# Fifteen convolution taps per step as ScalarE products that accumulating DMAs add onto the sums, in a delta-rule attention kernel with new instruction orders

**Trace summary.** The page is one execution under the profiler, slowest core; times in us unless marked ns, Lnnn a source line. Parts: engine busy times, 40 slices in busy tenths (PEclk is TensorE's granted clock), DMA queues, the critical chain, the costliest instruction groups (busy, mean ns, idle before and its releaser), DMA issues. The chain is left out here.

```text
span 3695.8 us, 97209 instructions
## 1 busy us (share of the span) xinstructions
PE 3509.4 (95%) x37184; PEld 2598.4 (70%) x37184; DVE 3406.9 (92%) x8688; ACT 2603.2 (70%) x8696; POOL 289.8 (8%) x337
## 2 busy tenths in 40 slices
PE   6899999999999999999999999999999999999986
PEld 5677777767777777777777777777777777767764
DVE  7999999999999999999999999999999999999993
ACT  5676777666777667776767776667776677866673
POOL 0000000000000000000000000000000000000000
PEclk9999999999999999999999999999999999999988
DMA  4000000000000000000000000000000000000000
GB/s 155 2 18 19 19 10 16 13 19 19 17 9 18 13 19 19 13 13 13 19 19 19 11 14 13 19 19 17 9 18 13 19 19 13 13 13 19 13 7 6
DMA packets 29162, 68.11 MB, mean 18 GB/s; under 512 B 6828, under 2 KB 7340, under 8 KB 28440
## 3 DMA queue, kind: packets, MB, share of 16 engines
q1 hardware_dynamic: 19992, 45.10, 3.7%
q0 software_dynamic: 8704, 16.78, 3.2%
HBM read 45.09 MB, written 33.55 MB: 21 GB/s over the span
## 5 line engine op out<-in xcount | busy, mean ns | idle before, releaser
L1450 DVE SCALAR_TENSOR_TENSOR my<-vT,mw,my 128x256 f32<-128x256 f32 x5888 | 2430.5, 477 | 34.3 <-ACT my L1033 20.7
L626 PE MATMUL dense<-xsh,w 128*128 128x256 f32 x2048 | 484.7, 383 | 1.5
L626 PEld LDWEIGHTS dense<-xsh,w 128*128 128x128 f32 x2048 | 370.2, 191 | 70.4 <-ACT xr L1085 8.4
L420 PE MATMUL front<-xsh,wv 128*128 128x256 f32 x1024 | 245.2, 393 | 3.8 <-ACT xsh L791 3.1
L567 PE MATMUL dense<-xk,wfk 128*128 128x256 f32 x1024 | 242.7, 391 | 0.0
L604 PE MATMUL dense<-cm,ym 128*128 128x512 f32 x512 | 228.3, 599 | 14.8 <-ACT ym L1041 14.3
L659 PE MATMUL dense<-wo,ms 128*128 128x512 f32 x512 | 238.5, 609 | 2.0 <-ACT ms L1137 1.4
L420 PE MATMUL front<-xsh,wk 128*128 128x256 f32 x1024 | 238.3, 385 | 0.0
L579 PE MATMUL dense<-wr,xr 128*128 128x512 f32 x512 | 233.6, 599 | 0.0
L420 PE MATMUL front<-xsh,wq 128*128 128x256 f32 x1024 | 231.9, 379 | 0.0
L583 PE MATMUL dense<-wfv,ka 128*128 128x512 f32 x512 | 230.2, 592 | 0.0
(11 more groups left out here) (179 smaller groups left out, 6639.3 us busy)
## 6 DMA issues: line engine op xcount, KB each, us to landing
xa<-in_x SPq DMA_DIRECT2D x32, 512.0 KB, 3.8
out<-xb POOLq DMA_DIRECT2D x32, 512.0 KB, 6.1
w<-in_w SPq DMA_DIRECT2D x1, 2048.0 KB, 17.5
wv<-in_wv SPq DMA_DIRECT2D x1, 1024.0 KB, 6.7
wk<-in_wk SPq DMA_DIRECT2D x1, 1024.0 KB, 7.9
wq<-in_wq SPq DMA_DIRECT2D x1, 1024.0 KB, 8.5
wfk<-in_wfkT SPq DMA_DIRECT2D x1, 1024.0 KB, 7.4
wr<-in_wrT SPq DMA_DIRECT2D x1, 1024.0 KB, 9.6
```

The lines of the kernel that those rows point to most:

```text
L420: i = e.matmul(by_batch(front[pair % 2][:, c * W:(c + 1) * W]), wt[:, k, hs(c0 + c)], xsh[s % 2][:, k, :, 1:1 + P], start=(k == 0), stop=( ...
L626: e.matmul(by_batch(o), w1[:, k, hs(2 * pair + c)], xsh[s % 2][:, k, :, 1:1 + P], start=(k == 0), stop=False)
L1450: i = e.scalar_tensor_tensor(o, vT[s % 2][:, c, :, off:off + P], mw[:, col:col + 1], o, ALU.mult, ALU.add)
```

**Old kernel.**

| | before |
|---|---|
| median of 3 runs (range) | 3683.89 us (3681.42 to 3687.07) |
| the profiled execution's own time, its span | 3697.55 us, 3695.8 us |
| TensorE matmul busy | 3509.4 us, 95% |
| TensorE weight load busy | 2598.4 us, 70% |
| VectorE busy | 3406.9 us, 92% |
| ScalarE busy | 2603.2 us, 70% |
| GpSimd (POOL) busy | 289.8 us, 8% |
| mean granted TensorE clock | 0.979 |

**Computes.**

```python
def dwconv_causal(x_cl, w):
    k = w.shape[1]
    xp = jnp.pad(x_cl, ((0, 0), (0, 0), (k - 1, 0)))
    return jax.lax.conv_general_dilated(xp, w[:, None, :], (1,), 'VALID', dimension_numbers=('NCH', 'OIH', 'NCH'), feature_group_count=x_cl.shape[1])

def multiscale_conv(v, ms_w3, ms_w15, ms_w31, kernel_mix_w, channel_mixer_w):
    b, l, h, d = v.shape
    x = jnp.swapaxes(v.reshape(b, l, h * d), 1, 2)
    outs = [dwconv_causal(x, w) for w in (ms_w3, ms_w15, ms_w31)]
    y = jnp.concatenate(outs, axis=1)
    y = y.reshape(b, h, 3 * d, l).transpose(0, 3, 1, 2)
    y = y @ kernel_mix_w
    y = (y.reshape(b, l, h * d) @ channel_mixer_w).reshape(b, l, h, d)
    return y
...
logits = (hdn @ fusion_w2 + fusion_b2).reshape(b, L, h, 3)
wts = jax.nn.softmax(logits, -1)
o = wts[..., 0:1] * ms_out + wts[..., 1:2] * delta_out + wts[..., 2:3] * v_direct
```

**Patch.**

`LEAD` gives for each head how many leading taps of its three blocks VectorE no longer does: one for heads 0 and 1 (as before), two for head 2, five for head 3. For tap round r of a head, ScalarE multiplies the shifted v by the tap's weights into a new buffer `prod` (`multiply_taps`), and a DMA issued from POOL's queue adds `prod` onto `my` in SBUF (`add_taps`). There is one `prod`: ScalarE writes it again only after the DMA before has landed, and VectorE's first taps of the head wait for the head's last DMA. That is five rounds, or fifteen block taps, in a step. `lgT`, the transposed logits' copy, now lies in `hd[0]`, a part of `xr`. The orders of calls of POOL, TensorE, ScalarE and VectorE are new.

```diff
 SH = SK - 1
 VH = max(TAPS) - 1
 NF = 3 * H
+LEAD = (1, 1, 2, 5)
+ADDED = [sum(LEAD[:h]) - h for h in range(H + 1)]
...
 def tap_plan(h):
 
     blocks = [((3 * h + p) // CB, (3 * h + p) % CB) for p in range(3)]
-    return sorted((t, p, *blocks[p]) for p in range(3) for t in range(1, TAPS[blocks[p][0]]))
+    return sorted((t, p, *blocks[p]) for p in range(3) for t in range(LEAD[h], TAPS[blocks[p][0]]))
...
         ym = sb("ym", P, CB, W)
         ms = sb("ms", P, NB, D)
         xsum, xneg, xsq = sb("xsum", P, NB), sb("xneg", P, NB), sb("xsq", P, NB)
...
         bq, nk = sb("bq", P, NB, 2 * H), sb("nk", P, NB, H)
-        bqT, lgT = sb("bqT", P, W), sb("lgT", P, W)
+        bqT = sb("bqT", P, W)
         bt, gt, g = sb("bt", P, NB, H), sb("gt", P, NB, H), sb("g", P, NB, H)
...
 
 
...
         mix_mm, mix_done = signal("mix_mm", H), signal("mix_done", H)
         ms_mm, ms_copied, ms_done = signal("ms_mm", NB), signal("ms_copied", NB), signal("ms_done", NB)
 
...
         chain = Chain(semaphore("tap_chain"))
+
+        def adds_before(s, h, r):
+
+            return taps_added, 16 * (s * ADDED[H] + ADDED[h] + r)
 
...
 
+            def add_taps(s, h, r):
+                e.wait_ge(*tap_zero.upto(s, h))
+                e.wait_ge(*tap_products.upto(s, ADDED[h] + r))
+                e.dma_start(my[h % 2][:, :, :], prod[:, :, :], accum_op=ALU.add).then_inc(taps_added, 16)
+
             def add_out(s):
                 e.wait_ge(x_copied[s % 2], s // 2 * 16 + 16)
                 e.wait_ge(*xb_done.upto(s))
@@ -383,15 +397,20 @@
                 f, k, c = i < NS, 1 <= i <= NS, i >= 2
                 if f:
                     deviation(i)
+                if k:
+                    add_taps(i - 1, 2, 0)
+                    add_taps(i - 1, 3, 0)
+                    add_taps(i - 1, 3, 1)
                 if c:
                     invert_o(i - 2, 0)
-                if k:
+                    invert_o(i - 2, 1)
+                if k:
+                    add_taps(i - 1, 3, 2)
+                    add_taps(i - 1, 3, 3)
                     norms_q(i - 1)
-                if c:
-                    invert_o(i - 2, 1)
+                    norms_k(i - 1)
+                if c:
                     add_out(i - 2)
-                if k:
-                    norms_k(i - 1)
 
         def tensor_program(e):
             e.wait_ge(zeroed, N_ZEROED)
...
                 if c:
+                    turn_tokens(i - 2, 3)
+                    inverse_Z(i - 2, 5)
+                    ffn_key(i - 2, 0)
+                    half_W(i - 2)
+                    ffn_key(i - 2, 1)
                     half_X(i - 2)
+                    ffn_out(i - 2, 0)
+                    solve(i - 2, 1)
+                    key_state(i - 2, 0)
                     kernel_mix(i - 2, 2)
-                    key_state(i - 2, 0)
-                    ffn_out(i - 2, 1)
                     solve(i - 2, 0)
-                    solve(i - 2, 1)
+                if k:
+                    project(i - 1, 4)
+                if c:
                     outputs(i - 2, 0)
                     outputs(i - 2, 1)
-                if k:
-                    project(i - 1, 4)
-                if c:
+                    ffn_out(i - 2, 1)
                     state(i - 2, 0)
+                    kernel_mix(i - 2, 3)
                     state(i - 2, 1)
-                    kernel_mix(i - 2, 3)
                     channel_mix(i - 2, 0)
                     channel_mix(i - 2, 1)
                 if k:
...
-                    attend(i - 2, 1)
-                if k:
-                    inverse_W(i - 1, 4)
-                    ffn_key(i - 1, 0)
-                    turn_tokens(i - 1, 3)
-                    inverse_Z(i - 1, 4)
                 if f:
                     project(i, 3)
+                if c:
+                    turn_o(i - 2, 0)
+                if k:
+                    inverse_W(i - 1, 4)
+                if c:
+                    turn_o(i - 2, 1)
+                    attend(i - 2, 0)
+                if k:
+                    inverse_Z(i - 1, 4)
+                if c:
+                    attend(i - 2, 1)
                 if k:
                     inverse_W(i - 1, 5)
-                    ffn_key(i - 1, 1)
-                    inverse_Z(i - 1, 5)
-                    ffn_out(i - 1, 0)
-                    half_W(i - 1)
-                    key_state(i - 1, 1)
 
         def scalar_program(e):
             e.wait_ge(zeroed, N_ZEROED)
...
 
+            def multiply_taps(s, h, r):
+
+                if s or ADDED[h] or r:
+                    e.wait_ge(*adds_before(s, h, r))
+                for p in range(3):
+                    j, c = (3 * h + p) // CB, (3 * h + p) % CB
+                    off, col = VH - (TAPS[j] - 1) + r + 1, WOFF[j] + c * TAPS[j] + r + 1
+                    i = e.activation(by_batch(prod[:, p, :]), vT[s % 2][:, c, :, off:off + P], ACT.Copy, scale=mw[:, col:col + 1])
+                i.then_inc(tap_products.sem, 1)
+
             def copy_mix(s, h):
                 e.wait_ge(*mix_mm.upto(s, h))
                 if s and h == 0:
...
@@ -1240,44 +1258,62 @@
                     exp_logits(i - 2)
                 if k:
                     tanh_beta(i - 1)
-                    first_taps(i - 1, 2)
-                    scale_B(i - 1, 0)
-                if c:
-                    weigh_ms(i - 2, 0)
-                if k:
-                    copy_mix(i - 1, 0)
                 if f:
                     normalize(i, 0)
-                    normalize(i, 1)
-                if k:
+                if k:
+                    scale_B(i - 1, 0)
+                    first_taps(i - 1, 2)
                     scale_B(i - 1, 1)
                 if f:
+                    normalize(i, 1)
                     copy_xnT(i, 0)
+                if c:
+                    weigh_delta(i - 2, 0)
+                if k:
+                    copy_mix(i - 1, 0)
+                if c:
+                    weigh_ms(i - 2, 0)
+                if f:
                     copy_xnT(i, 1)
                 if c:
-                    weigh_delta(i - 2, 0)
+                    weigh_delta(i - 2, 1)
+                if k:
+                    multiply_taps(i - 1, 3, 0)
+                    first_taps(i - 1, 3)
+                if c:
                     weigh_v(i - 2, 0)
                     weigh_ms(i - 2, 1)
+                    weigh_v(i - 2, 1)
                     square_o(i - 2, 0)
-                if k:
-                    mix_half(i - 1)
-                if c:
-                    weigh_v(i - 2, 1)
-                    weigh_delta(i - 2, 1)
-                    normalize_o(i - 2, 0)
+                if f:
+                    take_raw_halo(i, 1)
+                if k:
+                    multiply_taps(i - 1, 3, 1)
                 if f:
                     copy_raw(i, 0)
-                if k:
-                    first_taps(i - 1, 3)
-                if c:
+                if c:
+                    square_o(i - 2, 1)
+                if f:
+                    copy_raw(i, 1)
+                if k:
+                    mix_half(i - 1)
+                    multiply_taps(i - 1, 3, 2)
+                if f:
+                    take_raw_halo(i, 2)
+                if c:
+                    normalize_o(i - 2, 0)
+                    normalize_o(i - 2, 1)
                     copy_oT(i - 2, 0)
-                if f:
-                    take_raw_halo(i, 1)
-                    take_raw_halo(i, 2)
-                if c:
-                    square_o(i - 2, 1)
-                    normalize_o(i - 2, 1)
                     copy_oT(i - 2, 1)
+                if k:
+                    multiply_taps(i - 1, 3, 3)
+                    copy_tokens(i - 1, 2)
+                    copy_W(i - 1)
+                    spread_X(i - 1)
+                    join_X(i - 1)
+                    copy_tokens(i - 1, 3)
+                    scale_v(i - 1, 0)
+                    copy_half_W(i - 1)
 
         def vector_program(e):
             e.wait_ge(zeroed, N_ZEROED)
...
                 for t, p, j, c in plans[h][lo:hi]:
-                    if t == 1:
+                    if t == LEAD[h]:
                         e.wait_ge(*tap_zero.upto(s, h))
+                        if LEAD[h] > 1:
+                            e.wait_ge(*adds_before(s, h, LEAD[h] - 1))
                     else:
                         e.wait_ge(*last_tap[h, p])
                     o = by_batch(my[h % 2][:, p, :])
...
                 if i == 2:
                     prepare_weights()
                 if c:
+                    taps(i - 2, 3, 12, 13)
+                    taps(i - 2, 3, 10, 11)
                     taps(i - 2, 3, 15, 16)
-                    taps(i - 2, 2, 46, 47)
-                    taps(i - 2, 3, 16, 17)
-                    taps(i - 2, 2, 47, 48)
-                    taps(i - 2, 3, 17, 18)
-                    taps(i - 2, 2, 48, 49)
-                    step_Y(i - 2, 4)
```

(287 more changed lines are left out.)

190 lines of the change are left out of this document (43 added, 147 removed).

**Estimate beforehand.** TensorE was taken as close to the bound, VectorE close behind. Cutting TensorE's idle time by 1.5 us in each of 32 steps gives 48 us, 3683.9 - 48 = 3636 us, 8 times in 10 between 3592 and 3690 us.

**Effect.** The edit saved 2.7% of the run time.

| | before | after |
|---|---|---|
| median | 3682.65 us (3681.36 to 3687.07, 4 runs) | 3583.97 us (3581.87 to 3585.34, 4 runs) |
| ratio | | 0.9729, 95% interval 0.9713 to 0.9746 |
| span of the profiled execution | 3695.8 us | 3583.2 us |
| mean granted TensorE clock | 0.979 | 0.987 |

The kernel is 98.7 us faster, where 48 us were forecast; the two profiled spans are 112.6 us apart, since the profiled execution of before (3697.55 us) was itself some 15 us over its median.

What follows compares the result with a forecast made beforehand.

Steps and rivals of the forecast that it cites:

- No matmul goes away, so VectorE's 198 us are not the gain: Whole kernel: the change removes no TensorE matmul, so the 198 us of VectorE work do not count as gain.
- VectorE loses 6.2 us a step, ScalarE gains 6.5 us: Each step: 15 taps at 0.41 us leave VectorE, 6.2 us; 15 products at 0.43 us go to ScalarE, 6.5 us.
- TensorE's idle time falls from 3.6 to 2.1 us a step: Steady steps: with VectorE's slack doubled, TensorE loses 2.1 us a step instead of 3.6, 48 us less over 32 steps.
- The gain can only be TensorE's idle time: TensorE, steady steps: the gain is at most its idle time, 3.6 x 32 = 115 us.
- The floor near 3,570 us: Whole kernel: lowest time thought possible, with a gain of at most 115 us of TensorE's idle time.
- Most of the series of products and landings lies beside other work: Head 3's four rounds: most product and landing time lies beside other ScalarE work; VectorE waits only for the last landing.
- the danger that was named: Each step exposes a product round and landing, 7.4 us against 6.2 saved; 2 us a step lost, 3,750 us; slower 0.17.

**Why the forecast had the right direction and half the size.**

The main cause of the gain: new orders and VectorE's relief are worth little one without the other, because TensorE was held by two engines in turn. With the new orders alone the kernel took 3670.5 us, 13 us less than before. With the fifteen taps left out and the old orders it took 3681.3 us, no measurable gain. With the new orders and the fifteen taps left out it took 3552.3 us, 133 us less than the 3685.3 us of before beside it. Products and adds cost some 32 us of that: the kernel after takes 3584.0 us.

Taking (1 - granted clock) x span off the median of each shows it without the clock: 3620 us before, 3617 us for the new orders alone, 3616 us for the taps left out alone, 3513 us for both, 3537 us for the kernel after (the clock has three digits, so each is good to some 2 us).

The waits say why. From 150 to 3400 us, TensorE waited 79.6 us for ScalarE and 13.4 us for VectorE in the kernel before. Taking the taps away left 80.8 and 12.7 us. The new orders alone left 15.5 us for ScalarE but 83.4 us for VectorE, which had become the late one. In the kernel after, with both, 16.6 and 0.5 us are left.

Point by point:

- **"No matmul goes away, so VectorE's 198 us are not the gain": right.** With the old orders the whole relief, for free, moved nothing.
- **"VectorE loses 6.2 us a step, ScalarE gains 6.5 us": right.** 199.6 us less of taps and 210.3 us of products over 32 steps.
- **"TensorE's idle time falls from 3.6 to 2.1 us a step": right in kind, a little small.** It fell to 1.75 us.
- **"The gain can only be TensorE's idle time": wrong, and the step that failed.** It took TensorE's busy time as fixed because the matmuls were the same. Idle time gave 1.8 x 32 = 58 us in place of the 48 us, which alone would have led to some 3,625 us. The other 40 of the 98.7 us came out of busy time, which the sum had at nothing: in the profiled executions it fell from 109.0 to 107.2 us a step. The floor near 3,570 us, all idle time gone, fell with that step: the new orders without the fifteen taps ran in 3552.3 us, with 32.2 us of idle time left between 150 and 3400 us.
- **What the lost busy time was.** Part is the clock. Between the profiled executions stretches at 0.50 of full speed cost 1.2 us a step before and 0.4 us after, but the profiled execution of before was rich in them. By (1 - clock) x span it lost 80 us, a median execution of before (clock 0.983) 63 us and one of the kernel after 45 us: at most 18 of the 98.7 us. That leaves some 22 us, 0.7 us a step. It is not the clock, as steps without a half-clock stretch shrank as well, from 111.4 to 108.6 us in the mean, by 1.0 us more than idle time did. It may be waits shorter than a matmul's modelled end: the Trainium skill, "Perfetto Trace Analysis" (Summary: the profiler window per engine type), says that TensorE's reported end is an estimate, and the profile says that these ends are modelled. No run here measures that part by itself.
- **"Most of the series of products and landings lies beside other work": right for these orders, and not free.** VectorE's and ScalarE's waits for landings were 25.3 and 7.9 us in the stretch. The whole offload still cost 32 us, which the sum had at nothing. Hardly any of it is waiting for products or landings on TensorE's side (16.6 us for ScalarE in the stretch, 15.9 us with the taps left out): TensorE's stops without a semaphore rose from 14.7 to 33.4 us and the clock's loss from 0 to 11.9 us. Where the same products were set into the old orders two in a row, those waits were 215.8 and 169.8 us and the kernel took 4042.7 us: the danger that was named, a landing exposed in each step, is real and was priced too low at 3,750 us.

The largest single wait was not the cause. It was TensorE's 1.5 us a step for ScalarE's scaled gram matrix. Moving that work earlier in the old order made the kernel 1.15% slower, since its gains were not ready. Moving it back in the new order restored the wait and cost some 11 us of 99, with fewer stops and half-clock stretches beside it.

The direction was right for the reason that was given, TensorE's idle time; that the measured time lies below the forecast comes from the part that was left out. Open: which of the many moves in the orders matter; the 0.7 us a step above; and the best that another placement could do, of the offload in the old orders or of the fifteen taps on VectorE in the new ones.

**What to carry to other kernels.**

When two engines are both over 90% busy and the third feeds them, read which engine ends the bottleneck's waits before relieving one: if it isn't the one that you relieve, the freed time turns into that engine's own waits (94.7 to 247.2 us here). Then ask which engine would be late next, since removing either limit alone gained next to nothing here. And a bottleneck's busy time is no floor: check the granted clock step by step, and compare steps with and without a dip, before a gain is bounded by idle time. One profiled execution can be off in just that: here it was 15 us over the median, by its clock. The accumulating DMAs through a single buffer were nearly hidden here or part of a loss of 10%, by where their products stood: leave more than a landing between two rounds, and between the last and its reader.

**What the runs showed of the hardware.**

The half clock doesn't follow from one idle gap. In the kernel before, the same wait of 1.53 us was followed by a clock of 0.50 near 1081 us and by none near 1531 us; between 150 and 3400 us 19 of 29 such waits were. The kernel after with ScalarE's old sequence of the scaled gram matrix and the first tap has the wait 30 times and loses 3.4 us to the clock in all.

TensorE sometimes stops inside a run of small matmuls, with no semaphore to wait for, as here in the kernel after (start, us, instruction):

```profile
1600.78 0.63 PE L521 MATMUL cell<-Wq,Xq 32*32 32x16 f32 x52
...
1602.45 0.30 PE L521 MATMUL cell<-Wq,Xq 32*32 32x16 f32 x12 [1.05 <-issue]
```

```profile
1601.00:1602.00 1.00, 0.40 (x48) 0.30 (x37) 1.00 (x3) 1.00 (x5) 0.00 (x0) 1.00 0.88 295
```

The DMA engines are 88% busy there, but not with the adds, which are on q0. From 1600 to 1602 us the queues moved (packets, MB, share):

```profile
q1 hardware_dynamic: 219, 0.45, 81.3%
q8 instruction: 1, 0.02, 3.0%
q0 software_dynamic: 1, 0.00, 0.0%
```

The adds don't bring the stops by themselves. In the same stretch they sum to 3.0 to 4.9 us in the four kernels with the old orders, 4.3 us in the one with the adds; to 14.3 us with the new orders alone and 14.7 us with the taps left out too; and to 33.4 us in the kernel after but 17.5 us in the one that differs from it by ScalarE's exchange and has the same adds. They can cost more than their own time: in the kernel after, each of the six half-clock stretches between 150 and 3400 us began within some 3 us of the start of such a stop, of 1.0 to 2.3 us.
